# Second expert layer: block stores moved to ScalarE's queue, row preparation split between two engines

### What is the reference?

```python
def _block(x, ...):                       # L1_attn, its end
    ...
    out = jnp.concatenate([out_fw, out_bw], axis=-1) @ proj_w.T + proj_b
    mu = out.mean(-1, keepdims=True)
    var = out.var(-1, keepdims=True)
    return (out - mu) / jnp.sqrt(var + 1e-05) * ln_w + ln_b

def _L1_ffn_ref(x, router_w, w1, w2):     # 8 experts, 2 per token
    tokens = x.reshape(-1, hidden)
    logits = tokens @ router_w.T
    topv, topi = jax.lax.top_k(logits, K)
    w = jax.nn.softmax(topv, axis=-1).astype(tokens.dtype)
    gate = jnp.zeros((T, n_experts), tokens.dtype).at[jnp.arange(T)[:, None], topi].add(w)
    out = jnp.zeros_like(tokens)
    for e in range(n_experts):
        h = jax.nn.gelu(tokens @ w1[e].T, approximate=False)
        y = h @ w2[e].T
        out = out + gate[:, e:e + 1] * y
    return out.reshape(bsz, seq, hidden)

x = x + _layernorm(_L1_attn_ref(_layernorm(x), ...))
x = x + _layernorm(_L1_ffn_ref(_layernorm(x), ...))
```

### What does the change do?

Stores of sorted blocks are issued on ScalarE, one block after their eviction or later; SyncE only issues the loads, up to the ring's four. The normalisations move from VectorE to ScalarE as one activation with scale and bias for each tile (VectorE computes minus mean times scale for it). VectorE and ScalarE prepare a half in two groups of 8 tiles and three steps, in turns; for the second half, ScalarE's steps stand at blocks 2, 7 and 12 of the loop. Its router work now starts at block 13, a unit per block, and its counts stand at block 25 (they began at block 4, with a unit every fourth block, and stood at 24). The bias of the projection is added by the forward Mamba direction, where VectorE copied the result out of PSUM.

```diff
@@ -1209,6 +1212,8 @@
             for dst, src in ((xproj_w, w["xproj_w"]), (out_w, w["out_w"]), (proj, proj_dram)):
                 sp.dma_start(dst[:, :, :], src.rearrange("(k p) n -> p k n", p=P)).then_inc(late_loaded, 16)
             sp.dma_start(dt_w[:, :], w["dt_w"]).then_inc(late_loaded, 16)
+            if not adds:
+                sp.dma_start(bias[:, :], row_of(bias_dram).broadcast_to([P, DIM])).then_inc(late_loaded, 16)
 
...
@@ -1610,7 +1615,7 @@
                     own = y[:, 2 * half:2 * half + 2, :]
                     if not adds:
                         wait_from(dve, stored, 16 * b)
-                        dve.tensor_copy(own, pp).then_inc(proj_read, 1)
+                        dve.tensor_tensor(own, pp, bias[:, :].unsqueeze(1).broadcast_to([P, 2, DIM]), ALU.add).then_inc(proj_read, 1)
                     else:
                         dve.wait_ge(fetched, 16 * b + 16)
                         dve.tensor_tensor(own, pp, own, ALU.add).then_inc(proj_read, 1)
...
-    AT_TURN, AT_LOGITS, AT_COUNTS = 4, 6, 24
+    SUBS, STEPS = 2, 3
+    AT_NORMAL, AT_TURN, AT_COUNTS = (2, 7, 12), 13, 25
...
-            def store(m):
-                h, n = m // BLOCKS, m % BLOCKS
-                sp.wait_ge(y_copied, m + 1)
-                sp.dma_start(sorted_y[h][n * P:(n + 1) * P, :], ys[:, m % RING, :]).then_inc(block_stored[m % RING], 16)
-
             fetch(0)
-            for i, v in enumerate(post):
+            for i, v in enumerate(affine):
                 sp.dma_start(rows[:, i, :], row_of(v).broadcast_to([P, DIM])).then_inc(rows_loaded, 16)
             sp.dma_start(wr[:, :, :], router_dram.rearrange("(k p) n -> p k n", p=P)).then_inc(loaded, 16)
             for k in range(KC):
@@ -1776,12 +1777,8 @@
             for c in range(HC):
                 sp.dma_start(w2[:, :, c, :], w2_dram[:, c * P:(c + 1) * P, :].rearrange("e p h -> p e h")).then_inc(w_loaded, 16)
             fetch(1)
-            for m in range(RING - 1):
+            for m in range(ALL):
                 load(m)
-            for m in range(ALL):
-                if m + RING - 1 < ALL:
-                    load(m + RING - 1)
-                store(m)
 
...
@@ -1897,11 +1894,10 @@
                     turn_hidden(m - 1)
                 if m > 1:
                     down(m - 2)
-                g, step = divmod(m - AT_TURN, TPB)
-                if 0 <= g < ROWS and step == 0:
-                    turn_input(ROWS + g)
-                if 0 <= g < ROWS and step == AT_LOGITS - AT_TURN:
-                    logits(ROWS + g)
+                if AT_TURN < m <= AT_TURN + ROWS:
+                    logits(ROWS + m - AT_TURN - 1)
+                if AT_TURN <= m < AT_TURN + ROWS:
+                    turn_input(ROWS + m - AT_TURN)
                 if m == AT_COUNTS:
                     counts(1)
             turn_hidden(ALL - 1)
@@ -1938,32 +1934,61 @@
                 wait_from(act, block_stored[m % RING], 16 * (m // RING))
                 act.activation(ys[:, m % RING, :], py[:, m % 2, 0:DIM], ACT.Copy).then_inc(y_copied, 1)
 
-            for u in range(ROWS):
-                copy_input(u)
+            def store(m):
+                h, n = m // BLOCKS, m % BLOCKS
+                act.wait_ge(y_copied, m + 1)
+                act.dma_start(sorted_y[h][n * P:(n + 1) * P, :], ys[:, m % RING, :]).then_inc(block_stored[m % RING], 16)
+
+            def normalise(h, step, sub):
+                order = STEPS * SUBS * h + SUBS * step + sub
+                act.wait_ge(stats_done, order + 1)
+                for i in range(TILES // SUBS):
+                    t = TILES // SUBS * sub + i
+                    at = TILES * h + t
+                    src = joined[:, t, :] if step < STEPS - 1 else core.X[:, at, :]
+                    to = joined[:, t, :] if step < STEPS - 1 else xn[:, h, t, :]
+                    last = act.activation(to, src, ACT.Identity, bias=core.row_rs[:, 1, at:at + 1], scale=core.row_rs[:, 0, at:at + 1])
+                    if step == STEPS - 1 and t % TPB == TPB - 1:
+                        last.then_inc(xn_ready, 1)
+                if step < STEPS - 1:
+                    last.then_inc(normal_done, 1)
+
+            for step in range(STEPS):
+                for sub in range(SUBS):
+                    normalise(0, step, sub)
+                    if step == STEPS - 1:
+                        for u in range(ROWS // SUBS * sub, ROWS // SUBS * (sub + 1)):
+                            copy_input(u)
             exp_gap(0)
             copy_block(0)
             for m in range(ALL):
                 if m + 1 < ALL:
                     copy_block(m + 1)
+                if m > 2:
+                    store(m - 3)
                 bend(m)
                 if m > 0:
                     copy_hidden(m - 1)
                 if m > 1:
                     take(m - 2)
-                g, step = divmod(m - AT_TURN, TPB)
-                if 0 <= g < ROWS and step == 0:
-                    copy_input(ROWS + g)
+                if m in AT_NORMAL:
+                    for sub in range(SUBS):
+                        normalise(1, AT_NORMAL.index(m), sub)
+                if AT_TURN <= m < AT_TURN + ROWS:
+                    copy_input(ROWS + m - AT_TURN)
                 if m == AT_COUNTS:
                     exp_gap(1)
             copy_hidden(ALL - 1)
             take(ALL - 2)
+            store(ALL - 3)
             take(ALL - 1)
+            store(ALL - 2)
+            store(ALL - 1)
 
         @block.vector
         def _(dve):
             chain = Chain(dve, chain_dve)
             dve.wait_ge(consts, 3)
-            dve.wait_ge(rows_loaded, 16 * 3)
 
             def stats_of(tiles, own):
                 for t, tile in enumerate(tiles):
@@ -1975,31 +2000,28 @@
                 y, v, half, t = (core.row_rs[:, i, own] for i in range(4))
                 chain.mark(dve.tensor_scalar(v, core.row_mv[:, own, 1], LN_EPS, None, ALU.add))
                 rsqrt(dve, chain, y, v, half, t)
-
-            def normal(to, tile, t):
-                return dve.tensor_scalar(to, tile, core.row_mv[:, t, 0:1], core.row_rs[:, 0, t:t + 1], ALU.subtract, ALU.mult)
-
-            def prepare(h):
-                mine = slice(TILES * h, TILES * (h + 1))
-                wide = lambda i: rows[:, i, :].unsqueeze(1).broadcast_to([P, TILES, DIM])
-                xb = core.X[:, mine, :]
-                dve.wait_ge(fetched, 16 * (h + 1))
-                chain.link(dve.tensor_tensor(joined[:, :, :], joined[:, :, :], wide(0), ALU.add))
-                for again in range(2):
-                    stats_of([joined[:, t, :] for t in range(TILES)], mine)
-                    for t in range(TILES):
-                        chain.mark(normal(joined[:, t, :], joined[:, t, :], mine.start + t))
-                    chain.wait()
-                    if not again:
-                        chain.link(dve.tensor_tensor(joined[:, :, :], joined[:, :, :], wide(1), ALU.mult))
-                        chain.link(dve.tensor_tensor(joined[:, :, :], joined[:, :, :], wide(2), ALU.add))
-                chain.link(dve.tensor_tensor(xb, xb, joined[:, :, :], ALU.add))
-                dve.sem_inc(joined_free, 1)
-                stats_of([core.X[:, t, :] for t in range(mine.start, mine.stop)], mine)
-                for t in range(TILES):
-                    last = normal(xn[:, h, t, :], core.X[:, mine.start + t, :], mine.start + t)
-                    if t % TPB == TPB - 1:
-                        last.then_inc(xn_ready, 1)
+                dve.scalar_tensor_tensor(out=v, in0=core.row_mv[:, own, 0], scalar=-1.0, in1=y, op0=ALU.mult, op1=ALU.mult).then_inc(stats_done, 1)
+
+            def prepare(h, step, sub):
+                first = TILES // SUBS * sub
+                tiles = slice(first, first + TILES // SUBS)
+                mine = slice(TILES * h + tiles.start, TILES * h + tiles.stop)
+                wide = lambda i: rows[:, i, :].unsqueeze(1).broadcast_to([P, TILES // SUBS, DIM])
+                part, xb = joined[:, tiles, :], core.X[:, mine, :]
+                if step == 0:
+                    dve.wait_ge(fetched, 16 * (h + 1))
+                else:
+                    dve.wait_ge(normal_done, (STEPS - 1) * SUBS * h + SUBS * (step - 1) + sub + 1)
+                if step == 1:
+                    dve.wait_ge(rows_loaded, 16 * 2)
+                    chain.link(dve.tensor_tensor(part, part, wide(0), ALU.mult))
+                    chain.link(dve.tensor_tensor(part, part, wide(1), ALU.add))
+                if step == 2:
+                    chain.link(dve.tensor_tensor(xb, xb, part, ALU.add))
+                    if sub == SUBS - 1:
+                        dve.sem_inc(joined_free, 1)
+                source = core.X[:, mine, :] if step == 2 else part
+                stats_of([source[:, t, :] for t in range(TILES // SUBS)], mine)
 
             def take_logits(u):
                 own = slice(u % ROWS * TPB, (u % ROWS + 1) * TPB)
@@ -2079,7 +2101,9 @@
```

(29 more changed lines are left out.)

### What does the profiler show before the change?

One profiled execution on the slowest core, in us unless ns is written; L12 is line 12 of the kernel. 1 busy time (PEld: TensorE's weight loads), 2 busy tenths in 40 slices (PEclk: granted clock), 3 DMA queues, 4 the chain that ended last, 5 costly groups with the idle time before them and its releaser, 6 DMA issues. The chain is left out here.

```text
span 7036.6 us, 67314 instructions
## 1 busy us (share of the span) xinstructions
PE 4767.9 (68%) x20004; PEld 2416.9 (34%) x20004; DVE 4734.1 (67%) x10620; ACT 2778.3 (39%) x5353; POOL 2769.2 (39%) x1955
## 2 busy tenths in 40 slices
PE   4300105989977989877988871666638888568884
PEld 2200003545533333322333331433314444334443
DVE  6799995544447999977999987002066766745556
ACT  3222221111116666636666630222214444167780
POOL 1398893000017888766878862011031111010000
PEclk7655557999989999998999995888868989789997
DMA  0100000000003444433444442011032221044430
GB/s 29 58 0 0 0 1 14 0 24 0 0 13 117 144 140 142 140 120 104 148 147 144 146 130 97 29 53 51 30 93 72 75 65 53 3 74 76 73 52 31
DMA packets 252879, 473.10 MB, mean 67 GB/s; under 512 B 33215, under 2 KB 166783, under 8 KB 252287
## 3 DMA queue, kind: packets, MB, share of 16 engines
q1 hardware_dynamic: 246398, 452.28, 22.4%
q0 software_dynamic: 6144, 16.79, 0.8%
HBM read 408.02 MB, written 60.95 MB: 67 GB/s over the span
## 5 line engine op out<-in xcount | busy, mean ns | idle before, releaser
L1562 POOL TENSOR_TENSOR bw_G<-bw_G,bw_Cs 128x1024 f32<-128x1024 f32 x256 | 611.3, 2392 | 193.6 <-DVE bw_G L1631 192.2
L1562 POOL TENSOR_TENSOR fw_G<-fw_G,fw_Cs 128x1024 f32<-128x1024 f32 x256 | 611.2, 2391 | 193.4 <-DVE fw_G L1631 192.0
L1631 DVE TENSOR_TENSOR_SCAN bw_G<-bw_dA,bw_B 128x1024 f32<-128x1024 f32 x256 | 584.8, 2284 | 32.2 <-ACT bw_dA L1414 6.6
L1631 DVE TENSOR_TENSOR_SCAN fw_G<-fw_dA,fw_B 128x1024 f32<-128x1024 f32 x256 | 584.8, 2284 | 31.0 <-ACT fw_dA L1414 5.0
L1266 PE MATMUL bw_py<-bw_G,ident 128*128 128x512 f32 x1024 | 492.6, 604 | 6.9 <-POOL bw_G L1562 5.6
L1266 PE MATMUL fw_py<-fw_G,ident 128*128 128x512 f32 x1024 | 491.6, 603 | 6.4 <-POOL fw_G L1562 5.1
L2953 DVE CUSTOM_DVE_ANT_0 causal_prob<-causal_far,causal_pscore 128x384 f32<-128x384 f32 (+3 forms) x512 | 243.7, 486 | 279.6 <-PE causal_pscore L2716 278.2
L478 PE MATMUL scan_pk<-ident,qkv 64*128 64x64 f32 x384 | 51.9, 317 | 542.9 <-ACT scan_kqv L506 509.9
L1414 ACT ACTIVATE fw_dA<-fw_delta,fw_A 128x511 f32<-128x511 f32 x512 | 334.9, 716 | 155.8 <-DVE fw_G L1631 155.3
L1414 ACT ACTIVATE bw_dA<-bw_delta,bw_A 128x511 f32<-128x511 f32 x512 | 334.9, 717 | 153.2 <-DVE bw_G L1631 152.5
L523 ACT ACTIVATE scan_seen<-scan_states 128x1024 f32<-128x1024 f32 x128 | 131.1, 1024 | 617.6 <-DVE scan_states L635 470.7
(11 more groups left out here) (483 smaller groups left out, 11756.7 us busy)
## 6 DMA issues: line engine op xcount, KB each, us to landing
fw_Cs<-c_rows SPq DMA_DIRECT2D x256, 512.0 KB, 3.7
bw_Cs<-c_rows SPq DMA_DIRECT2D x256, 512.0 KB, 3.7
lsh_stack<-lsh_query_parts SPq DMA_DIRECT2D x256, 128.0 KB, 3.1
causal_stack<-qk_parts SPq DMA_DIRECT2D x256, 128.0 KB, 7.0
lsh_others<-lsh_angles SPq DMA_DIRECT2D x64, 256.0 KB, 4.0
qk_parts<-causal_parts SPq DMA_DIRECT2D x24, 512.0 KB, 4.1
sorted_x<-scan_blank SPq DMA_DIRECT2D x2, 4992.0 KB, 24.0
moe_xs<-sorted_x SPq DMA_DIRECT2D x78, 128.0 KB, 2.2
```

The costliest lines, as they stand in the source:

```text
L1562: pool.tensor_tensor(G[:, s % REUSE, :, :], G[:, s % REUSE, :, :], Cs[:, s % RING, :, :], ALU.mult).then_inc(hc_ready, 1)
L1631: dve.tensor_tensor_scan(flat(G[:, s % REUSE, :, :]), flat(dA[:, s % RING, :, :]), flat(B[:, s % 2, :, :]), 0.0, ALU.mult, ALU.add).then_i ...
```

### How fast was the old version?

| what | value |
|---|---|
| time, median of 3 executions | 7050.34 us (7034.27 to 7051.7) |
| time of the profiled execution | 7038.41 us |
| its span, mean granted clock | 7036.6 us, 0.843 |
| busy: PE, DVE, ACT, POOL | 4767.9, 4734.1, 2778.3, 2769.2 us |
| fetch of the Mamba result, first half, issued | at 4219.0 us |
| scatter of the first half, first issue | at 4328.5 us |
| first and last load of a block, 78 in all | at 4384.7 and 5084.7 us |
| last eviction of a block | at 5101.5 us |

### What was predicted before the run?

The prediction took TensorE to become the limit once its load waits went. Savings of 280 us in the block loop, 20 in the first scatter and 15 ahead of it, 315 us off 7050, gave 6735 us, between 6665 and 6830.

### Did it help?

The edit saved 5.3% of the run time.

| kernel | median of the runs, us | ratio to before | 95% interval |
|---|---|---|---|
| before, in the same comparison | 7042.31 | 1 | |
| after | 6670.12 (6657.09 to 6674.42) | 0.9468 | 0.9447 to 0.9489 |

The account below looks back on a forecast made before the run.

Parts of the forecast that it names:

- The cause of the gain: Block loop: TensorE idles 3.03 us for a load that stands behind a store in SyncE's order; this wait goes.
- the pace of a block once the wait was gone: Block loop: TensorE becomes the limit at 5.4 us a block, so the 78 blocks fall from 717 to about 421 us.
- ScalarE's normalisations between the blocks: First half of the block loop: ScalarE adds 48 normalisations of some 0.4 us each, of which 15 us are exposed.
- The first scatter: First scatter: GpSimd is busy 45.30 us, in the second 30.79 us; VectorE's preparation now pauses there, so 20 us go.
- The preparation ahead of it: Before the first scatter: a bias addition and 48 normalisations leave VectorE, 24 us; some comes back, 15 us counted as saved.

### Why was the prediction right in direction and low in size?

The prediction was 6735 us, within 6665 to 6830 us; 6670 us was measured, 5 us inside the range. It counted 315 us saved, and 372 us were. That it is inside is in part luck: the loop gained 68 us more than counted, while the first scatter gave 6 us less, and the stretch behind the loop, for which nothing had been counted, took 12 us more in the profiled run. Without these two the time would have been some 18 us lower, below the range.

**The cause of the gain: right.** It said that TensorE waited in each block for a load that stood behind a store in SyncE's order, and that this wait would go. Before the change TensorE waited 284.7 us for block loads, of which 68.4 us were the start of the loop. After it, it waited 58.5 us, of which 54.0 us were that start. The waits of the kernel before, between 4387 and 5104 us (who waited for whom, us in total, times, longest us):

```profile
...
PE moe_px L1855 <- DMA moe_xs<-sorted_x: 284.7, 75, 68.4
...
```

And those of the kernel after, between 4357 and 4560 us; the loop's second half adds none of these two:

```profile
...
PE moe_px L1852 <- DMA moe_xs<-sorted_x: 58.5, 2, 54.0
PE moe_px L1852 <- ACT moe_xsT L1920: 13.4, 4, 4.6
...
```

With the stores alone moved to ScalarE's queue the kernel took 6654 us, and the loop of 78 blocks 338 us in place of 717. That is the whole gain. The queue itself was not the cause, or for some 13 us only: with loads and stores both on SyncE, and only one number changed so that it runs four loads ahead in place of three, the kernel took 6668 us. What had cost some 366 us was that each load was issued only after the store of a block that ended just before the load's block had to begin; the 2.2 us to its landing then lay bare in every block. The Trainium skill says on its page "DMA: Bandwidth & Descriptors", section "Issuing engines are not separate DMA queues", that DMAs issued by different engines run on the same 16 DMA engines, and that spreading them saves only the time of the issue. These two runs agree: 0.9471 of the time before with the second queue, 0.949 without it, and the intervals overlap.

**The step that failed: the pace of a block once the wait was gone.** I took TensorE's busy time of 6.2 us a block at a granted clock of 0.85, took a little off by feel, and used 5.4 us, 421 us for the loop; with 15 us for ScalarE 436 us. The loop took 367.8 us, and an undisturbed block 4.10 us. The 68 us between are the miss. The pace alone was off by more: with the stores alone moved, and so without ScalarE's normalisations, the loop took 338 us, 83 us less than 421. The busy time that I had started from was itself a result of the waits. Where TensorE had idled some 3 us for the load, the granted clock fell in most of the blocks towards the lower of its two levels, 1.2 GHz: the four matmuls with the first matrix took 1.98 us in one block and 3.67 us in the next. In 57 of the 78 blocks they took over 2.5 us before the change, in 6 after it, and in one with four loads ahead and nothing else changed. The stretches of these two blocks in the trace before (length; busy us and instructions of PE, PEld, DVE, ACT, POOL; granted clock; DMA share; GB/s):

```profile
...
4440.60:4448.60 8.00, 4.57 (x18) 2.78 (x18) 0.00 (x0) 1.85 (x4) 0.00 (x0) 1.00 0.11 33
4449.48:4453.15 3.67, 3.67 (x6) 1.51 (x7) 0.00 (x0) 0.00 (x0) 0.00 (x0) 0.54 0.00 0
...
```

The first block ran at 1.00, the slow matmuls of the next, behind a wait of 3.03 us, at 0.54. In the second half after the change TensorE idled 1 us in 165, the granted clock was 1.00, 2.4 GHz throughout, and the same four took 1.88 us in the blocks that the timeline shows there. Over the loop, TensorE's busy time fell from 240.40 + 227.48 = 468 us to 180.76 + 164.05 = 345 us, and its idle time from some 249 to 24 us. A third of the loop's gain was busy time. Not all of that is the clock: in the second half a block's share of the busy time fell from 227.48 / 39 = 5.8 to 164.05 / 39 = 4.2 us, and the block above that ran at 1.00, with its gaps, kept TensorE busy for 4.57 us. By this one block, as an estimate, some 1.3 of the 1.6 us are the clock, and the rest went because the matmuls then ran back to back. The pace could have been read from the trace before: those 4.57 us lie below the 5.4 us used, and without gaps a block came to 4.10 us. The 6.2 us also held the router's matmuls, which stand in the first half: its 240 us of busy time are 799 matmuls, the 227 us of the second half 707.

**ScalarE's normalisations between the blocks: mechanism right, size low.** I counted 15 us as exposed. The first half of the loop takes 203.70 us, against 175.30 us with the stores alone moved, 28.4 us more. In 13.4 us of it TensorE waits for ScalarE's copy of a turned block: 16 normalisations in a row hold ScalarE for about 8 us, at 0.50 us each, and a block of 4.1 us has no room for that. I had taken 0.4 us from VectorE's row. The end of the first such group, from the timeline after the change:

```profile
...
4373.74 5.01 ACT L1950 ACTIVATE moe_joined<-moe_joined,row_rs 128x256 f32<-128x256 f32 x10
...
4379.16 0.66 PE L1852 MATMUL moe_px<-ident,moe_xs 128*128 128x128 f32 x2 [4.58 <-ACT moe_xsT L1920]
...
4380.04 3.78 PE L1863 MATMUL moe_ph<-moe_w,moe_xsT 128*128 x4 [0.21 <-issue]
...
```

Another 180.76 - 171.28 = 9.5 us is longer busy time at a granted clock of 0.92 in place of 0.98: behind two such waits the four matmuls took 3.42 and 3.78 us, at 0.58 and 0.50. And the first block of the second half waits 4.5 us for its load, which must follow the second scatter; with the stores alone moved that wait was 0.5 us. These 4 us are not ScalarE's: the router's counts, on which the scatter hangs, stand at block 25 in place of 24, one block of 4.1 us later, and VectorE waited 30.9 us for them, against 22.7 us with the stores alone moved. No run moves the normalisations without the router's work, so this split is read from the two traces.

**The first scatter: mechanism right, 14 us in place of 20.** I said that GpSimd's scatter would be shorter once VectorE's preparation pauses during it. It pauses: VectorE was busy for 54.28 of 56 us of this stretch before and for 11.21 of 42 us after. Four of the 32 scatter issues took 4.15 to 4.80 us before, those that ran while VectorE added or multiplied two operands of 4096 numbers a partition; the others took about 0.96 us. These lines are from the timeline of the kernel before:

```profile
...
4347.23 0.98 POOL L1804 DMA_INDIRECT sorted_x<-moe_xn,moe_sloti  x1 [0.30 <-issue]
4348.06 4.42 DVE L1994 TENSOR_TENSOR moe_joined<-moe_joined,moe_rows 128x4096 f32<-128x4096 f32 x1
4348.52 4.80 POOL L1804 DMA_INDIRECT sorted_x<-moe_xn,moe_sloti  x1 [0.31 <-issue]
4352.52 4.42 DVE L1995 TENSOR_TENSOR moe_joined<-moe_joined,moe_rows 128x4096 f32<-128x4096 f32 x1
4353.63 4.15 POOL L1804 DMA_INDIRECT sorted_x<-moe_xn,moe_sloti  x1 [0.30 <-issue]
4356.98 2.39 DVE L1970 BATCH_NORM_STATS2 row_stats<-moe_joined 128x6 f32<-128x256 f32 x7
4358.09 0.96 POOL L1804 DMA_INDIRECT sorted_x<-moe_xn,moe_sloti  x1 [0.30 <-issue]
...
```

A stretched issue ends shortly after VectorE's operation, 0.84 us after the first one shown and 0.84 us after the second. Beside the statistics, of one tile each, the issues keep their 0.96 us. The four together lost 4.25 + 4.80 + 4.15 + 4.80 - 4 x 0.96 = 14.2 us, and the stretch became 14.3 us shorter. The size was there to be read: GpSimd was busy for 45.30 us in the first scatter and for 30.79 us in the second, 14.5 us less, and I had put 20 us. On the page "SBUF — State Buffer", section "Who interferes with whom", the Trainium skill says that a VectorE instruction with two SBUF inputs contends with a GpSimd instruction that reads SBUF; these lines agree. Where the same section tells of a tensor_tensor that did not stall a DMA, they differ, 4.15 to 4.80 us against 0.96 us, and the measurement decides.

**The preparation ahead of it: size near, with a part that was not named.** I counted 15 us for the bias addition and the normalisations that leave VectorE before the first scatter, and 16.7 us were measured. Of these, 3.1 us are another thing: VectorE's first operation began 10.6 us after the fetch was issued before the change, as it waited for the last of three rows of parameters too, and 7.4 us after the change, when the fetch had landed, since the rows are now waited for a step later. The rest of the stretch became 13.6 us shorter.

```profile
...
4229.56 4.43 DVE L1987 TENSOR_TENSOR moe_joined<-moe_joined,moe_rows 128x4096 f32<-128x4096 f32 x1 [16.74 <-DMA moe_rows<-in_l1a_ln_b]
...
```

```profile
...
4229.07 2.71 DVE L1995 BATCH_NORM_STATS2 row_stats<-moe_joined 128x6 f32<-128x256 f32 x8 [13.64 <-DMA moe_joined<-part]
...
```

The first line is from the timeline before the change, the second from the one after.

**What the sum hides.** The preparation in groups, with the old order of loads and stores put back, was worth 37 us by itself: 31 us ahead of the loop, and its normalisations fell into the waits for the loads. Beside the new order it is worth nothing that can be measured: 6654 us without it and 6670 us with it, in two comparisons of which the ratios are 0.9471 and 0.9468. The 31 us gained ahead of the loop are lost again as 29.7 us inside it.

**What stays open.** The stretch behind the loop, whose instructions are unchanged, took 928.3 us before, 940.3 us after, 932.2 with the stores alone moved, 936.4 with the preparation alone, and 928.1 with one load earlier. The two with the preparation in groups are the longest, but these are five single traces; whether that is the change or the spread of the runs was not tried. The difference does not arise in the expert layer: from the last eviction to the first normalisation of the bucket attention behind it all five take 65.6 to 66.1 us. The addition of the bias in the Mamba layer can't be seen: the fetch started at 4219.0 us before and 4221.6 us after, and at 4209.4 and 4220.4 us in two runs that leave that layer alone.

### What carries over to other kernels?

In a queue that is worked off in order, look at what stands ahead of each load: a store that waits for its block makes the load behind it late, even where a ring of four has a buffer free, and one more load ahead of it was worth as much here, within 13 us, as a second queue. When a wait goes, don't forecast with the busy time measured beside it; read the pace from instructions at the clock that the engine will have without the wait. And work put on an engine's idle time is free only as long as that idle time is there: ScalarE's normalisations had room in the waits for the loads, and made most of the 29.7 us that the loop lost once these waits were gone.

### What did the runs show of the hardware?

I had not expected the granted clock to be so large a part: with about the same matmuls, TensorE was busy 227.48 us at 0.86 and 164.05 us at 1.00 in the second half, and by the estimate above most of that difference is the clock. Nor that an indirect DMA issue of GpSimd would be held until a VectorE operation with two operands of 4096 numbers a partition had ended, 4.80 us in place of 0.96, while the statistics of one tile left it alone.
